# Layer 0's first sum by bank inside the adjacency load, with row sums of folded tiles

**Trace summary.** The page is one execution under the profiler, slowest core; times in us unless marked ns, Lnnn a source line. Parts: engine busy times, 40 slices in busy tenths (PEclk is TensorE's granted clock), DMA queues, the critical chain, the costliest instruction groups (busy, mean ns, idle before and its releaser), DMA issues.

```text
span 887.3 us, 9906 instructions
## 1 busy us (share of the span) xinstructions
PE 701.7 (79%) x3456; PEld 363.3 (41%) x3505; DVE 604.6 (68%) x968; ACT 409.3 (46%) x639; POOL 166.6 (19%) x177
## 2 busy tenths in 40 slices
PE   4565965999599257999999176497789999899895
PEld 4552442333245133444445055243234444344463
DVE  3794042999958758887986866879588778820414
ACT  4791041000122337777773348545477667600414
POOL 1000000677600000000000200555424423300000
PEclk9897987999799678999999555599799999999999
DMA  7768900121100000000000010694000000297001
GB/s 283 260 277 363 400 1 0 38 54 53 45 1 1 7 3 0 1 1 0 1 1 0 1 48 20 258 419 157 1 1 0 1 1 1 87 423 296 1 1 48
DMA packets 20692, 78.86 MB, mean 89 GB/s; under 512 B 2976, under 2 KB 10144, under 8 KB 12448
## 3 DMA queue, kind: packets, MB, share of 16 engines
q1 hardware_dynamic: 15776, 56.17, 16.2%
q0 software_dynamic: 4864, 22.03, 6.8%
HBM read 58.26 MB, written 19.92 MB: 88 GB/s over the span
## 4 chain that ended last, share of the span: by engine, by line
PE 42%; DVE 24%; issue 15%; POOL 6%; ACT 5%; POOLq 0%; DVEq 0%; DMA 0%; SPq 0%; ACTq 0%
PE PS L521 11%; DVE arena L1319 9%; PE PS L775 6%; POOL arena L490 6%; PE PS L502 5%; ACT arena L994 5%; PE PS L749 4%; PE PS L613 4%; PE PS L764 3%; DVE arena L1396 2%; DVE arena L1395 2%; DVE arena L1334 1%; PE PS L753 1%; DVE arena L1322 1%; DVE arena L1325 1%
## 5 line engine op out<-in xcount | busy, mean ns | idle before, releaser
L994 ACT ACTIVATE arena<-PS 128x1024 f32<-128x1024 f32 (+7 forms) x85 | 76.9, 914 | 221.0 <-PE PS L521 52.4
L994 ACT ACTIVATE arena<-arena 128x1024 f32<-128x1024 f32 (+18 forms) x128 | 117.3, 917 | 113.0 <-DVE arena L1322 89.5
L521 PE MATMUL PS<-AT,arena 128*128 128x512 bf16 x559 | 127.3, 382 | 13.2 <-DVE arena L1319 12.3
L994 ACT ACTIVATE arena<-arena,S 128x128 f32<-128x128 f32 (+1 forms) x116 | 84.2, 726 | 30.9 <-DVE S L1322 22.1
L935 PE MATMUL PS<-AT,arena 128*128 x366 | 88.0, 389 | 0.4
L521 PEld LDWEIGHTS PS<-AT,arena 128*128 128x128 bf16 x576 | 55.6, 98 | 76.6 <-issue 13.1
L1319 DVE TENSOR_TENSOR arena<-PS,arena 128x1024 f32<-128x1024 f32 (+8 forms) x56 | 62.4, 1124 | 19.0 <-ACT arena L994 11.1
L1325 DVE SCALAR_TENSOR_TENSOR arena<-arena 128x1024 f32<-128x1024 f32 (+3 forms) x51 | 61.0, 1196 | 15.6 <-ACT arena L994 15.1
L613 PE MATMUL PS<-arena 128*128 128x512 f32 x128 | 62.0, 629 | 11.3 <-DVE arena L1319 9.4
L420 POOL DMA_INDIRECT arena<-in_x_dram,arena x64 | 61.5, 961 | 46.3 <-DVE arena L1396 27.4
L775 PE MATMUL PS<-arena 128*128 128x512 f32 x128 | 60.3, 592 | 1.0 <-DVE arena L1325 1.0
(11 more groups left out here) (229 smaller groups left out, 1066.0 us busy)
## 6 DMA issues: line engine op xcount, KB each, us to landing
arena<-in_adj_dram SPq DMA_DIRECT2D x16, 1024.0 KB, 8.1
adjacency_transposed<-AT SPq DMA_DIRECT2D x16, 1024.0 KB, 15.6
AT<-adjacency_transposed SPq DMA_DIRECT2D x16, 1024.0 KB, 19.9
arena<-in_x_dram,arena POOLq DMA_INDIRECT x64, 2.5
features<-XC SPq DMA_DIRECT2D x1, 1024.0 KB, 5.1
weighted_features<-arena SPq DMA_DIRECT2D x1, 1024.0 KB, 5.1
out_dram<-XC SPq DMA_DIRECT2D x4, 256.0 KB, 2.3
AT<-adjacency_transposed,arena POOLq DMA_INDIRECT x16, 14.1
```

The costliest lines, as they stand in the source:

```text
L521: return nc.tensor.matmul(ACC[:, bank(n)], lhs[:, k, :], src[:, k, bank(n)], start=first, stop=k == T - 1 and lhs is XSl and not closing, ...
L994: return nc.scalar.activation(out_, in_, func, **kw)
```

**Starting point.**

| | us |
|---|---|
| time, median of 3 runs | 888.1 (888.0 to 888.21) |
| the profiled execution's own time | 889.03 |
| its span | 887.3 |
| TensorE busy | 701.7 (79%) |
| VectorE busy | 604.6 (68%) |
| ScalarE busy | 409.3 (46%) |
| GpSimd busy | 166.6 (19%) |

**Reference program.**

```python
def _lap_mul(A, x):
    d = 1.0 / jnp.sqrt(jnp.sum(A, axis=-1))
    return d[:, None] * (A @ (d[:, None] * x))
z = _lap_mul(A, x) @ W1 + b1
z = jax.nn.leaky_relu(z, negative_slope=0.1)
sq = jnp.sum(z * z, axis=-1)
d2 = sq[:, None] + sq[None, :] - 2.0 * (z @ z.T)
...
S = jnp.exp(-S / (2.0 * sigma))
order = jnp.argsort(-S, axis=-1)
ranks = jnp.argsort(order, axis=-1)
S = jnp.where(ranks < k, S, 0.0)
```

**Change tried.**

- GpSimd adds the two halves of each staged tile (FOLD, 1024 columns). ScalarE (three of four) and VectorE (one of four) sum those 1024 columns. A stage is free once it is folded and turned.
- After each group of four tiles ScalarE forms d, scales the features and makes their high part; GpSimd makes the low part.
- The tiles are turned in WRK alone, in quarters of 512 columns; ScalarE still copies halves, VectorE subtracts quarters.
- ACC holds the first sum from the load on. One (tile, bank) product, three matmuls, stands behind each quarter of turning once a group of features is there (from tile 6 on); the rest comes behind the load, the last four tiles bank by bank, and the banks' copies, z, its squares and transposes go bank by bank behind them.
- The norms are split into three parts in 128 x 16 form, turned by one matmul, and added to the distances by 16 matmuls of 128 columns per tile, in place of four of 512 columns against a row.

```diff
-        junk, vector_junk = at(32, N), at(40, N)
+        FOLD = [at(40, N // 2), at(44, N // 2)]
+        junk, vector_junk = at(48, N // 2, BF16), at(50, N // 2, BF16)
+        X0h, X0l, X0 = tiles(at(32, N, BF16)), tiles(at(36, N, BF16)), tiles(at(52, BANK))
...
-            return (s_vsum, t // 3 + 1) if t % 3 == 0 else (s_asum, t - t // 3)
+            return (s_vsum, t // TPB + 1) if t % TPB == 0 else (s_asum, t - t // TPB)
...
-                    sp.wait_ge(s_tr, 2 * (t - STAGES + 1))
-                    sp.wait_ge(*row_summed(t - STAGES))
+                    sp.wait_ge(s_tr, NB * (t - STAGES + 1))
+                    sp.wait_ge(s_fold, t - STAGES + 1)
...
+            def features_low(g):
+                pool.wait_ge(s_xh, g + 1)
+                nc.gpsimd.tensor_tensor(X0l[:, rows_of(g), :], X0, X0h[:, rows_of(g), :], ALU.subtract).then_inc(s_xl, 1)
+
+            for t in range(T):
+                pool.wait_ge(s_ald[t % STAGES], 16 * (t // STAGES + 1))
+                if t >= 2:
+                    pool.wait_ge(*row_summed(t - 2))
+                nc.gpsimd.tensor_tensor(FOLD[t % 2], stage[:, t % STAGES, 0:N // 2], stage[:, t % STAGES, N // 2:N],
+                                        ALU.add).then_inc(s_fold, 1)
+                if t > TPB and t % TPB == 1:
+                    features_low(t // TPB - 1)
+            features_low(NB - 1)
...
+            def product0(k, n):
+
+                for lhs, src_ in ((X0h, ATh), (X0h, ATl), (X0l, ATh)):
+                    ins = nc.tensor.matmul(ACC[:, bank(n)], lhs[:, k, :], src_[:, k, bank(n)],
+                                           start=k == 0 and lhs is X0h and src_ is ATh,
+                                           stop=k == T - 1 and lhs is X0l, skip_group_check=True)
+                return ins
+
+            def products_of(g):
+
+                for n in range(g):
+                    for k in bank_tiles(g):
+                        yield k, n
+                for k in range((g + 1) * TPB):
+                    yield k, g
+
             pe.wait_ge(*reached("constants"))
+            waiting = iter(())
...
+                for q in range(NB):
+                    if t >= 1:
+                        pe.wait_ge(s_lo, NB * (t - 1) + q + 1)
+                    for k in bank_tiles(q):
+                        ins = nc.tensor.transpose(WRK[:, k * P:(k + 1) * P], stage[:, t % STAGES, k * P:(k + 1) * P], ident[:, :])
                     ins.then_inc(s_tr, 1)
-
-
-            pe.wait_ge(s_lo, 2 * T)
-            propagate(split=1).then_inc(raises("sums0"), 1)
+                    if t >= TPB and t % TPB == 2 and q == NB - 1:
+                        pe.wait_ge(s_xl, t // TPB)
+                        waiting = products_of(t // TPB - 1)
+                    for k, n in itertools.islice(waiting, 1):
+                        product0(k, n)
+
+            pe.wait_ge(s_lo, NB * T)
+            for k, n in waiting:
+                product0(k, n)
+            for k in range(T - TPB):
+                product0(k, NB - 1)
+            pe.wait_ge(s_xl, NB)
             pe.wait_ge(s_w0, 64)
...
+            for n in range(NB + 2):
+                if n < NB:
+                    for k in range(T - TPB, T):
+                        ins = product0(k, n)
+                    ins.then_inc(s_s0, 1)
+                if 1 <= n <= NB:
+                    turn_bank(0, n - 1, W1)
+                if n >= 2:
+                    pe.wait_ge(s_zb, n - 1)
+                    for t in bank_tiles(n - 2):
+                        ins = nc.tensor.transpose(ACC[:, t * P:(t + 1) * P], Z[:, t, :], ident[:, :])
+                    ins.then_inc(s_zt, 1)
+            pe.wait_ge(*reached("norm_parts"))
+            nc.tensor.matmul(WRK[0:3 * T, 0:P], NORM_PARTS.rearrange("p v t -> p (v t)"), IDENT16,
+                             start=True, stop=True).then_inc(raises("norms_T"), 1)
 
             pe.wait_ge(*reached("zT_copied"))
-            pe.wait_ge(*reached("z_row_least"))
             for t in range(T):
                 if t >= 2:
                     pe.wait_ge(s_top, t - 1)
                 dst = HALF[t % 2]
+                if t == 1:
+                    pe.wait_ge(*reached("norms_T_copied"))
 
                 for n in range(NB):
-                    nc.tensor.matmul(dst[:, bank(n)], ZT[:, t * P:(t + 1) * P], ZT[:, bank(n)], start=True, stop=False)
-                for n in range(NB):
-                    c = slice(n * BANK, (n + 1) * BANK)
-                    ins = nc.tensor.matmul(dst[:, c], SEL[0:AUG, :], NR[0:AUG, c], start=False, stop=True)
+                    nc.tensor.matmul(dst[:, bank(n)], ZT[:, t * P:(t + 1) * P], ZT[:, bank(n)], start=True, stop=False,
+                                     skip_group_check=True)
+                if t == 0:
+                    pe.wait_ge(*reached("norms_T_copied"))
+                for b in range(T):
+                    ins = nc.tensor.matmul(dst[:, b * P:(b + 1) * P], BLOCK_PICK[0:3 * T, b:b + 1].to_broadcast([3 * T, P]), NORMS_T,
+                                           start=False, stop=b % TPB == TPB - 1, skip_group_check=True)
...
+            def row_sum(t):
+                if t % TPB:
+                    act.wait_ge(s_fold, t + 1)
+                    if t >= 2:
+                        act.wait_ge(s_asum, t - t // TPB - 1)
+                    f(junk, FOLD[t % 2], ACT.Copy, accum_out=c_("rs")[:, t:t + 1]).then_inc(s_asum, 1)
+
+            def features_high(g):
+
+                own = (g * TPB, (g + 1) * TPB)
+                act.wait_ge(s_x, 16)
+                act.wait_ge(*row_summed(g * TPB))
+                act.wait_ge(*row_summed(own[1] - 1))
+                link(f(c_("lnr", *own), c_("rs", *own), ACT.Ln))
+                link(f(c_("d", *own), c_("lnr", *own), ACT.Exp, scale=-0.5))
+                if g >= 1:
+                    act.wait_ge(s_xl, g)
+                for i, t in enumerate(bank_tiles(g)):
+                    ins = f(X0[:, i, :], XC[:, t, :], ACT.Identity, scale=c_("d")[:, t:t + 1])
+                link(ins)
+                copy(X0h[:, rows_of(g), :], X0).then_inc(s_xh, 1)
+
             for t in range(T):
...
+                for h in range(H):
+                    act.wait_ge(s_tr, NB * t + UB * (h + 1))
+                    kk = slice(h * T // H, (h + 1) * T // H)
+                    copy(ATh[:, kk, t * P:(t + 1) * P], tiles(WRK)[:, kk, :]).then_inc(s_hi, 1)
+                if t >= 1:
+                    row_sum(t - 1)
+                if t >= TPB and t % TPB == 0:
+                    features_high(t // TPB - 1)
+            row_sum(T - 1)
+            features_high(NB - 1)
+            for n in range(NB + 2):
+                if n < NB:
+                    act.wait_ge(s_s0, n + 1)
+                    sums_bank(0, n)
+                if 1 <= n <= NB:
+                    act.wait_ge(s_zb, n)
+                    for t in bank_tiles(n - 1):
+                        ins = f(DG[:, t, :], Z[:, t, :], ACT.Square, accum_out=c_("sq")[:, t:t + 1])
+                    if n == NB:
+                        ins.then_inc(raises("z_squared"), 1)
+                if n >= 2:
+                    act.wait_ge(s_zt, n - 1)
+                    ins = copy(ZT[:, bank(n - 2)], ACC[:, bank(n - 2)])
             ins.then_inc(raises("zT_copied"), 1)
-            act.wait_ge(*reached("z_row"))
-            copy(NR[0:AUG, :], WRK[0:AUG, :]).then_inc(raises("z_row_high"), 1)
-            act.wait_ge(*reached("z_row_rest"))
-            copy(NRL[0:AUG, :], NRR[0:AUG, :]).then_inc(raises("z_row_low"), 1)
+            act.wait_ge(*reached("norms_T"))
+            copy(NORMS_T, WRK[0:3 * T, 0:P]).then_inc(raises("norms_T_copied"), 1)
...
+            def vector_row_sum(t):
+                if t % TPB == 0:
+                    dve.wait_ge(s_fold, t + 1)
+                    if t >= TPB:
+                        dve.wait_ge(*row_summed(t - TPB))
+                    nc.vector.tensor_scalar(vector_junk, FOLD[t % 2], 1.0, None, ALU.mult, ALU.add,
+                                            accum_out=c_("rs")[:, t:t + 1]).then_inc(s_vsum, 1)
+
             for t in range(T):
-                for g in range(2):
-                    dve.wait_ge(s_hi, 2 * t + g + 1)
-                    kk = slice(g * T // 2, (g + 1) * T // 2)
-                    tt(ATl[:, kk, t * P:(t + 1) * P], tiles(HALF[t % 2])[:, kk, :], ATh[:, kk, t * P:(t + 1) * P],
+                for q in range(NB):
+                    if q % UB == 0:
+                        dve.wait_ge(s_hi, H * t + q // UB + 1)
+                    tt(ATl[:, rows_of(q), t * P:(t + 1) * P], tiles(WRK)[:, rows_of(q), :], ATh[:, rows_of(q), t * P:(t + 1) * P],
                        ALU.subtract).then_inc(s_lo, 1)
...
+                if t >= 1:
+                    vector_row_sum(t - 1)
             for n in range(NB):
                 zn = Z[:, rows_of(n), :]
                 dve.wait_ge(s_pb, n + 1)
```

(83 more changed lines are left out.)

**Outcome.** Faster: a run takes 3.3% less time than it did.

The changed kernel takes 858.32 us (median of 4 runs, 857.25 to 860.27) against 888.05 us for the kernel before: 0.967 of it (95% interval 0.9656 to 0.9684). The profiled execution took 857.99 us, its span is 856.2.

The account below looks back on a forecast made before the run. It took load plus first sum, then full-width norms, to bound the path to the first search, and TensorE to limit the search afterwards. 9 + 23 - 3 = 29 us gained, to 859; predicted 860 us, 849 to 873 at 8 in 10.

Parts of the forecast that it names:

- an earlier end of the sum: First sum, partly moved into the load: to end near 109 us instead of 118.16, 9 us earlier.
- a shorter way from there to the first search: Between the first sum's end and the first search: about 13 us instead of 36.5, 23 us gained.
- a slower search: Search loop: 2 to 4 us lost over 16 tiles, counted as 3 in the sum.
- The load was to end 11 us later: Load: estimated to end near 80 us, with 63 of the 192 matmuls (14 us) moved into it.
- the step that took ScalarE's load per tile to stay "about the same": Load: ScalarE some 3.4 us a tile before; afterwards half-width sums but added feature work, so about the same.
- a tighter hand-over in the one PSUM buffer: Load: one PSUM buffer instead of two makes the hand-over between turning, copy and subtraction tighter; no separate size given.
- The step that took 29 us for the remaining 129 matmuls: Behind the load: 129 matmuls remain, 29 us, so the first sum ends near 109 us.
- Some 7 us for the last bank and the norms: Behind the sum: only the last bank's copy, turning, z, squares and small norm operations remain, some 7 us.
- TensorE would become the limit: Search loop: TensorE takes 4.8 to 4.9 us a tile against some 4.7 for VectorE's two passes.
- the first tile of distances, 4 to 7 in the forecast: Just before the first search: one tile of distances, 4 to 7 us.
- the forecast's own rule: Search loop: the slower of TensorE and VectorE sets the time per tile.
- The way to the slower side: Load: single PSUM buffer serialises the work, about 7 us a tile; load ends at 122, kernel 900 us; slower by over 0.2%: 0.04.

**Why the prediction was right, and where its terms missed.**

The time was forecast at 860 us and came to 858.3, from 888.05. The main cause of the gain is that the norms left their full width: as a 128 x 16 block turned by one matmul, put into the kernel before alone, they brought it from 886.46 to 873.18 us, 13.3 us. It is a part of the change that the title does not name, and the largest by the medians, but less than half. Two further parts make most of the rest: with the 63 matmuls taken out of the load again the changed kernel took 868.93 us (10.6 more), and with the work behind the sum in order of stages, not of banks, 861.51 us (3.2 more). The three come to 27.1 of the 29.7 us. That is a rough account, since the first part was added to the kernel before and the others taken from the kernel after, on another occasion than the changed kernel's own time.

The forecast added up an earlier end of the sum (9 us), a shorter way from there to the first search (23) and a slower search (3 lost). The measured terms are 8.1, 22.2 and 1.0 lost. The first two fell short by 0.9 and 0.8 us and the third cost 2 less, so that the total came this near is in part luck.

- **The sum was forecast to end 9 us earlier, and ended 8.1 earlier** (110.04 against 118.16 us). The load was to end 11 us later, near 80, and did, at 79.8 against 68.7. The other terms: 6.9 us of waiting for the last row sum and the scaled features are gone, the matmuls behind the load take 28.0 us where all 192 took 42.5, and 2.2 us of other work stand among them. But the step that took ScalarE's load per tile to stay "about the same" missed how it comes: plain tiles follow each other after 3.1 us, and then TensorE stands 3.3, 3.3 and 2.1 us while ScalarE forms d, scales and splits four tiles of features in one piece. The forecast put the longer load down to products and to a tighter hand-over in the one PSUM buffer. The products cost 6.0 of the 11.0 us (the load without them ended at 73.8); in the other 5 the pauses stand, and the hand-over shows little, at 3.1 us for a plain tile where the load before took 3.6 a tile on average, waits for arriving tiles among them. That the load ended when forecast is luck in this. Of the 13.6 us of matmuls moved into it 7.6 were gained in this way; the rest of the 10.6 us is mainly granted clock: 0.85 against 1.00 behind the load, and 0.95 us more in the first tile of distances.
- **The step that took 29 us for the remaining 129 matmuls left out what stands among them.** They took 0.22 us each as forecast, 28.0 us, but three pieces of turning and transposing for the banks already done (0.89, 0.89 and 0.44 us) belong to the order by bank: 30.2 us.
- **The first search was forecast 13 us after the sum and came 14.2 after it**, against 36.5 before. Some 7 us for the last bank and the norms were 7.9, and the first tile of distances, 4 to 7 in the forecast, took 5.33 + 1.01 us. Of the 22.2 us gained 1.1 are this tile's, which ran at a granted clock of 0.73 where it had 0.61 before. The parts show in the traces: the short norms alone leave 21.2 us between the sum and the first search, the changed kernel with the work by stage 19.65 (its first tile took 5.15 us, not 6.62), and by bank 14.2.
- **The search was to lose 2 to 4 us because TensorE would become the limit, and it lost 1.0: the step missed in its size and in its mechanism.** The 16 matmuls of 128 columns were forecast at 1.1 to 1.2 us and measured 1.01, 63 ns each. That gives TensorE 3.70 + 1.01 us a tile, level with VectorE's two passes, 2.31 + 2.38, so by the forecast's own rule, that the slower engine sets the pace, next to nothing would have been lost. What the chain shows is one half of PSUM going round, before and after: TensorE fills it, VectorE searches it, and only then is it filled again, while the other half takes its turn in between. Such a round, two tiles, took 9.36 us before (154.63 to 163.99) and takes 9.49 now (124.27 to 133.76); the 0.13 us more are the 1.01 in place of 0.88, and eight rounds make the 1.0 us. In a round each engine now waits once, 0.16 us, for the other. The forecast read its price from eight matmuls of the same form, with 64 rows of weights, that show 0.62 us in the record: pipelined matmuls overlap there, and from one start to the next group's it is 0.55, 69 ns each. The Trainium skill ("TensorE: Matmul & The Clock Gate", Back-to-back issue gap) gives about 81 ns a matmul for 128 columns in a stream and 131 for 512; the trace shows 63 and 216 and decides. Its formula for a single gap at full clock, 55.8 and 215.8 ns by its figures, agrees for 512 columns and not for 128.
- **The way to the slower side**, that turning, copying and subtracting wait on each other in one PSUM buffer, at 7 us a tile, did not come: a plain tile takes 3.1 us. The trace shows the overlap, TensorE turning a tile from 27.78 while VectorE subtracts the one before until 29.4; that the quarters of 512 columns allow it is read from the waits of the kernel, and no run took them away. What the forecast counted only as shorter sums is the fold, which also frees the stages early: without it the sums of 128 x 2048 take 1.90 and not 1.05 us on ScalarE, stages come free later, and the kernel took 868.23 us, 9.9 more.

What stays open: whether another place for the three pieces of feature work would give back their pauses. With the scaling on VectorE each was 0.5 us shorter, and the time of 856.12 us can't be told from 858.32 by the intervals. It also stays open why the granted clock of the first tile of distances differs from kernel to kernel.

**What to carry to other kernels.**

When a small vector (here 2048 norms) is blown up to full-width passes, look at every pass on the chain that stands before the next big stage: 128 x 16 operations of 0.2 us replaced passes of 0.7 to 5.6 here, and no other single part of this change measured more than their 13.3 us. Work moved into the waits of a load is gained only in part (7.6 of 13.6 us here), and the granted clock behind the load was 1.00 with it and 0.85 without; price both, and price what the reorder puts between the matmuls that are left. Where two engines hand two buffers to and fro, a round of one buffer (fill, drain and hand-over) sets the pace when neither engine is clearly slower: 0.13 us more of filling cost 0.13 us in every round here. Where one engine gets extra work in one piece, look for whose buffers stand still in that time, not only at its mean load per tile.

**What the runs showed of the hardware.**

With the features scaled by VectorE, its product of two operands in SBUF, 128 x 512, was recorded with 0.69 us alone and with 2.40 to 2.42 us when it started 0.5 us into GpSimd's fold of 2.35 us, three times in the load; it ended 0.55 us behind the fold. The subtractions that read PSUM and one operand in SBUF stayed at 0.68 us on average in the same load. The Trainium skill ("SBUF — State Buffer", SBUF: two separate sides) says that a VectorE instruction with two SBUF inputs and a GpSimd instruction that reads SBUF take a shared pair of ports by an exclusive lock, and that the one that starts second waits for the whole of the other; the trace agrees, and it shows the wait as busy time of VectorE.

TensorE's granted clock in the first tile of distances was 0.61 in the kernel before, 0.73 in the changed kernel and 0.76 in the changed kernel with the work behind the sum by stage, each time behind a stretch of short matmuls with waits between; its eight wide matmuls took 6.58, 5.33 and 5.15 us there and 3.70 in the tiles that followed.
